# A decoder layer on one core: VectorE's picks, decay products and group norms in another order within a channel tile, the low-rank product one place later

**Trace summary.** The page is one execution under the profiler, slowest core; times in us unless marked ns, Lnnn a source line. Parts: engine busy times, 40 slices in busy tenths (PEclk is TensorE's granted clock), DMA queues, the critical chain, the costliest instruction groups (busy, mean ns, idle before and its releaser), DMA issues.

```text
span 2401.4 us, 35542 instructions
## 1 busy us (share of the span) xinstructions
PE 2175.7 (91%) x11660; PEld 1576.9 (66%) x11661; DVE 965.1 (40%) x3159; ACT 578.5 (24%) x1738; POOL 382.4 (16%) x536
## 2 busy tenths in 40 slices
PE   5877998999899989998999899989998996899998
PEld 3555766777677766776777667767776774455554
DVE  0344344434453444344534443445344333222222
ACT  2121232212222322232223222322232232111111
POOL 0220121022112210221022102210221000111211
PEclk8978998989899989998999899989998998899999
DMA  8201100111011101110111011101100501433333
GB/s 300 70 18 44 37 35 1 45 62 36 1 45 62 36 1 46 62 36 1 45 62 36 1 46 62 36 1 45 53 1 1 231 20 50 140 61 61 63 66 60
DMA packets 34224, 124.82 MB, mean 52 GB/s; under 512 B 6221, under 2 KB 6861, under 8 KB 27566
## 3 DMA queue, kind: packets, MB, share of 16 engines
q1 hardware_dynamic: 25454, 99.36, 11.8%
q0 software_dynamic: 8320, 18.94, 4.2%
q10 hardware_dynamic: 288, 4.46, 0.5%
HBM read 97.23 MB, written 25.51 MB: 51 GB/s over the span
## 4 chain that ended last, share of the span: by engine, by line
PE 80%; DVE 10%; issue 4%; DMA 1%; ACT 1%; POOL 1%; SPq 0%; DVEq 0%; POOLq 0%; ACTq 0%
PE ps L462 36%; PE ps L840 7%; PE ps L821 5%; PE ps L822 5%; PE ps L812 4%; PE ps L601 4%; PE ps L528 3%; PE ps L828 2%; PE ps L641 2%; PE ps L558 2%; DVE space L1259 2%; DVE space L1261 2%; PE ps L559 2%; DVE space L1333 2%; PE ps L573 1%
## 5 line engine op out<-in xcount | busy, mean ns | idle before, releaser
L462 PE MATMUL ps<-space 128*128 128x256 f32 (+7 forms) x4720 | 1023.3, 357 | 47.7 <-DMA space<-in_ctxT 15.6
L462 PEld LDWEIGHTS ps<-space 128*128 128x128 f32 (+2 forms) x4720 | 734.7, 193 | 259.9 <-issue 121.3
L1104 ACT ACTIVATE space<-space 128x256 f32<-128x256 f32 x256 | 130.0, 508 | 715.4 <-DVE space L1339 704.6
L1339 DVE CUSTOM_DVE_ANT_0 space<-ps,space 128x256 f32<-128x256 f32 x256 | 108.3, 423 | 474.8 <-PE ps L822 463.4
L1333 DVE TENSOR_TENSOR space<-ps,space 128x256 f32<-128x256 f32 x256 | 108.3, 423 | 454.3 <-PE ps L812 453.3
L840 PE MATMUL ps<-space 128*128 128x512 f32 x512 | 284.6, 640 | 0.5 <-ACT space L1115 0.4
L821 PE MATMUL ps<-space 128*128 128x256 f32 x512 | 177.8, 432 | 12.2 <-issue 5.9
L822 PE MATMUL ps<-space 128*128 128x256 f32 x512 | 168.0, 413 | 0.0
L1609 POOL TENSOR_SCALAR space<-space 128x1 f32<-128x1 f32 (+1 forms) x80 | 20.7, 259 | 883.9 <-DVE space L1272 482.6
L1634 POOL TENSOR_TENSOR space<-space 128x1024 f32<-128x1024 f32 x40 | 86.8, 2172 | 464.2 <-DVE space L1225 464.2
L1115 ACT COPY space<-ps 128x128 f32<-128x128 f32 x256 | 67.9, 265 | 370.2 <-PE ps L462 370.2
(11 more groups left out here) (167 smaller groups left out, 2265.8 us busy)
## 6 DMA issues: line engine op xcount, KB each, us to landing
space<-in_w_experts SPq DMA_DIRECT2D x6, 2176.0 KB, 21.7
space<-routed_tokens SPq DMA_DIRECT2D x42, 258.0 KB, 2.6
space<-in_wk SPq DMA_DIRECT2D x8, 1024.0 KB, 4.8
space<-in_wv SPq DMA_DIRECT2D x8, 1024.0 KB, 5.8
space<-in_wr SPq DMA_DIRECT2D x8, 1024.0 KB, 4.7
space<-in_x SPq DMA_DIRECT2D x16, 512.0 KB, 3.6
space<-in_wg SPq DMA_DIRECT2D x8, 1024.0 KB, 5.6
space<-in_wo SPq DMA_DIRECT2D x8, 1024.0 KB, 4.8
```

What stands on the lines that cost most here:

```text
L462: last = mm(dst, a, b, start=(n == 0), stop=(n == len(pairs) - 1))
L1104: fn(prob[u % 2], prob[u % 2], ACT.Exp, bias=negmax[:, u % 4:u % 4 + 1], scale=-1.0, accum_out=psumr[:, u % 4:u % 4 + 1]).then_inc(s["exp_ ...
L1339: nc.vector.tensor_tensor_reduce(out=prob[u % 2], in0=ps[:, score_bank(u, alone), 0:T], in1=bias[p][:, u // XH, :], scale=-1.0, scalar=BIG ...
```

**Old kernel.**

| what | before |
|---|---|
| time, median of three runs | 2403.37 us |
| profiled execution, its time and its span | 2403.22 us, 2401.4 us |
| TensorE busy | 2175.7 us (91%) |
| VectorE busy | 965.1 us (40%) |
| ScalarE busy, GpSimd busy | 578.5 us (24%), 382.4 us (16%) |
| share of the chain that ended last on TensorE, on VectorE | 80%, 10% |
| granted TensorE clock over the span | 0.94 |
| granted clock from 1065 to 1090 us, about one channel tile | 0.89 |
| decay products (L1247), 7 in a tile | 364 ns each |
| picks (L1259 and L1261), three of each in a tile | 726 and 727 ns each |
| group norm (L1280), 4 in a tile | 390 ns each |

**Computes.**

```python
def reference(x, ctx_2048, itok, ...):
    x = x + attn(layernorm(x))            # the recurrence below
    x = x + xattn(layernorm(x), ctx_2048, itok)   # 16 heads, window of 9 keys, softmax
    x = x + moe(layernorm(x))             # 8 experts, the best 2 of each token

def attn(hidden):
    xx = shifted - hidden
    z = tanh((hidden + xx * time_maa_x) @ time_maa_w1)    # the low-rank product
    mix = einsum('btfd,fdc->fbtc', z, time_maa_w2)
    xw, xk, xv, xr, xg = hidden + xx * (time_maa_f + mix_f)
    r, k, v, g = xr @ W_r.T, xk @ W_k.T, xv @ W_v.T, silu(xg @ W_g.T)
    w = exp(-exp(tanh(xw @ time_decay_w1) @ time_decay_w2 + time_decay))
    # per head of 64: S = k v^T + w * S ; out = r (u * k v^T + S_before)
    out = group_norm(scan(r, k, v, w, u)) * ln_gamma + ln_beta
    return (out * g) @ W_o.T
```

**Change tried.** VectorE's pieces of a channel tile are put in another order. Before: statistics of the last tile in slot 0; first pick, norm of the last tile and second pick in slot 1; decay products of the next tile and third pick in slot 2. After: statistics and norm in slot 0; first and second pick in slot 1; third pick and decay products in slot 2, the third pick ahead of the query product and the division of that slot. Apart from this the low-rank product moves from the end of slot 2 and the first place of slot 3 to the first and second place of slot 3 on TensorE, and its tanh on ScalarE to the third place of slot 3.

```diff
@@ -677,7 +677,7 @@
                 if u == 0:
                     latent_columns(n)
                 elif u == 3:
-                    low_rank(n, 1)
+                    low_rank(n, 0)
                 elif u == 5:
                     pe.wait_ge(s["z_ready"], n + 1)
                     pe.wait_ge(s["kr_ready"], n + 1)
@@ -722,6 +722,8 @@
                     latent_rows(n)
                 elif u == 1:
                     hidden_transposes(n)
+                elif u == 3:
+                    low_rank(n, 1)
                 elif u == 6:
                     decay_low_rank(n)
                 elif u == 7:
@@ -770,8 +772,6 @@
                     return
                 if u == 1:
                     rotary_keys(n, m)
-                elif u == 2:
-                    low_rank(n, 0)
                 elif u == 5:
                     if r is not None:
                         pe.wait_ge(s["route_link"], r * 10 + 1)
@@ -1060,9 +1060,7 @@
             def front_b(n, r, m, u):
                 if n is None:
                     return
-                if u == 3:
-                    squash_low_rank(n)
-                elif u == 7:
+                if u == 7:
                     bank_out(kT, n, 0, 3, "k_mm", "k_ready")
                 elif u == 8:
                     bank_out(kT, n, 1, 2, "k_mm", "k_ready")
@@ -1082,6 +1080,8 @@
                     latents(n, m)
                 elif u == 1:
                     take_transposed(n, "h_transposed", hT[:, :, 1:T + 1], "h_ready")
+                elif u == 3:
+                    squash_low_rank(n)
                 elif u == 6:
                     squash_decay(n)
                 elif u == 9:
@@ -1280,16 +1280,23 @@
                     last = ts(rows, rows, gmv[:, k % 2, 2 * c:2 * c + 1], grstd[:, k % 2, c:c + 1], ALU.subtract, ALU.mult)
                 last.then_inc(s["o_normed"], 1)
 
-            def gram_piece(n, j):
-                k, q = divmod(j, 9)
-                if q in (2, 4, 6):
-                    pick_near(n, k, q // 2 - 1)
-                elif q == 5 and k + 1 < KT:
+            def gram_first(n, u):
+                k, q = divmod(u - GRAMS_FROM, 3)
+                if q == 0 and k >= 1:
+                    group_stats(n, k - 1)
+                elif q == 1:
+                    pick_near(n, k, 0)
+                elif q == 2:
+                    pick_near(n, k, 2)
+
+            def gram_second(n, u):
+                k, q = divmod(u - GRAMS_FROM, 3)
+                if q == 0 and k >= 1:
+                    group_norm(n, k - 1)
+                elif q == 1:
+                    pick_near(n, k, 1)
+                elif q == 2 and k + 1 < KT:
                     decay_queries(n, k + 1)
-                elif q == 1 and k >= 1:
-                    group_stats(n, k - 1)
-                elif q == 3 and k >= 1:
-                    group_norm(n, k - 1)
 
             def gate_output(n, ks):
                 for k in ks:
@@ -1478,10 +1485,10 @@
                     gate(n, 0, 3)
                 elif u == 14:
                     gate(n, 1, 2)
-                elif GRAMS_FROM < u <= GRAMS_TO:
-                    gram_piece(n, 3 * (u - GRAMS_FROM) - 1)
-                    if u == GRAMS_TO:
-                        group_stats(n, KT - 1)
+                elif GRAMS_FROM < u < GRAMS_TO:
+                    gram_first(n, u)
+                elif u == GRAMS_TO:
+                    group_stats(n, KT - 1)
                 elif u == 27:
                     gate_output(n, (0, 1))
                 elif u == 28:
@@ -1520,8 +1527,7 @@
                 elif u == 13:
                     decay_queries(n, 0)
                 elif GRAMS_FROM <= u < GRAMS_TO:
-                    gram_piece(n, 3 * (u - GRAMS_FROM))
-                    gram_piece(n, 3 * (u - GRAMS_FROM) + 1)
+                    gram_second(n, u)
                 elif u == 26:
                     group_norm(n, KT - 1)
                 elif u == 27:
```

**Estimate beforehand.** The prediction took TensorE to bound the kernel (91% busy, 80% of the chain of waits). 80 us of waits and 40 us of clock summed to 120 us, giving 2285 us, range 2245 to 2335.

**Effect.** The kernel now needs 5.3% less time.

After the change the kernel took 2276.79 us (median of four runs, 2272.62 to 2281.04) against 2403.05 us before in the same comparison: ratio 0.9465, 95% interval 0.9441 to 0.9488, 126 us less. The span of the profiled execution fell from 2401.4 to 2270.8 us, by 130.6 us.

What follows compares the result with a forecast made beforehand.

Steps and rivals of the forecast that it cites:

- the third pick's place: Channel tiles: the values' 2.1 us wait for VectorE's third pick goes in 28 of 32 tiles, 59 us.
- the decay products: VectorE, slot 2: 1.50 us ahead of the third pick; moved, they end some 1 us before the next Gram product.
- The norm's place: VectorE: 1.74 us group norm ahead of the second pick; moving it saves about half of near Gram products' 24.0 us.
- The low-rank product: TensorE: some 2 us of other work ahead exceeds its mean 1.4 us wait; some 9 of 11.2 us go.
- The clock: TensorE behind the values' wait: half rate for some 6 us, about 3 us lost; half of 28 tiles recover 40 us.
- the sum: Whole kernel: 80 us of waits and 40 us of clock, 120 us saved.
- The feared cost: Delayed query product, division and decay products reach the path: 112 us against 80 saved, 2435 us; slower had chance 0.02.

**Why the prediction held, and where its terms were wrong.**

**The main cause is the third pick's place.** In a channel tile TensorE's product with the values waits for VectorE's third pick. Before, the decay products of the next tile, the query product of the slot and the division stood between the row maximum and that pick; the values waited 2.1 us, 68.0 us in all. With the pick moved right behind the row maximum, the decay products put into its old place, and nothing else changed, the wait was 8.8 us in all and the time 2288.23 us, 0.9509 of before (0.9485 to 0.9533); the whole change has 0.9465.

**What had held the pick: not the decay products.** The forecast named the 1.50 us of decay products as what stood ahead of the third pick. That reading of the trace was wrong. It did no harm, since the change moves the pick ahead of the query product too, and the forecast's times put it right behind the row maximum. In the kernel before, VectorE was done with the decay products and then stood idle for another 0.76 to 0.79 us, because the query product (L1333) waited for TensorE's query matmuls (L812); the first line below is from the traced tile. The fourth tile of a sequence has no next tile and so no decay products: there VectorE stood idle 2.48 us ahead of the query product, and the values (L613) waited 2.08 us all the same (the other lines):

```profile
1081.78 0.42 DVE L1333 TENSOR_TENSOR space<-ps,space 128x256 f32<-128x256 f32 x1 [0.79 <-PE ps L812]
...
1129.04 0.42 DVE L1333 TENSOR_TENSOR space<-ps,space 128x256 f32<-128x256 f32 x1 [2.48 <-PE ps L812]
...
1129.88 0.72 DVE L1259 COPY_PREDICATED space<-space,ps 128x512 f32<-128x512 uint8 x1
...
1131.53 0.44 PE L613 MATMUL ps<-space 128*128 128x64 f32 x2 [2.08 <-DVE space L1261]
```

So it is in all seven later sequences: the pick came late because it stood behind a query product that was itself waiting for TensorE. By these rows, moving only the decay products behind the pick would have won nothing; that was not run.

**The size of that term was right.** The forecast took 28 of the 32 tiles, 59 us, since four belong to a first sequence without heads to hide behind. The wait fell by 59.2 us, and the first sequence took 222.93 us before and 222.94 us after. The decay products, now last in the slot, end 1.15 us ahead of the Gram product that wants them; some 1 us had been reckoned.

**The norm's place: right, and small.** The forecast moved the group norm out from ahead of the second pick; about half of the near Gram products' 24.0 us was to go, and 11.9 us went. These are fourteen waits of 0.85 us, two tiles of each later sequence: the tiles in which the norm ran beside GpSimd's products and took 1.74 us. With the norm moved alone the kernel took 2385.97 us, 0.9907 of before (0.9878 to 0.9936), and the values still waited 68.3 us for the third pick.

**The low-rank product: wrong.** The forecast gave its move 9 us, because some 2 us of other work came to lie ahead of a product that waited 1.4 us. The step that failed is that this other work, the scores, was taken as free to start. It was not: the scores need VectorE's query product, and that stands on VectorE right behind the very instructions (the mixed input, L1212) that the low-rank product waited for. So TensorE waits 1.55 us for the query product where it waited 1.21 us for L1212 (one sequence of each kernel). Over the kernel the two waits together were 15.1 us and became 17.4 us. With the low-rank product put back and VectorE's new order kept, the kernel took 2275.12 us, 0.9464 of before (0.9424 to 0.9504), where the whole change has 0.9465: no gain that can be measured.

**The clock: right mechanism, mis-sized.** The forecast had TensorE run at half rate behind the values' wait, some 3 us lost in a tile, and took the fall to go in half of the 28 tiles: 40 us. TensorE's busy time for the same 11660 records fell by 66.5 us. The fall went in all 28 tiles and had cost less in each: in the seven Gram stretches busy time fell by 45.4 us, 1.6 us a tile, and the granted clock went from 0.92 (0.94 in one) to 1.00. Another 11.4 us came from the stretches right behind five of them, of which nothing had been reckoned. That the waits caused the fall was shown by keeping them and filling them with matmuls whose result nobody reads: 656 more records, the same pick still deciding when the values start, clock 1.00 in the Gram stretch, and 2337.22 us, 0.9707 of before (0.9684 to 0.973). The Trainium skill, in TensorE: Matmul & The Clock Gate, Part 1: The HAM clock gate, says that a gate sets the clock by how busy the engine has recently been. The filled waits agree: 0.92 without and 1.00 with them.

**Why the sum held.** About 80 us of waits were forecast to go, and the terms named fell by 79.5 us, but new waits took part of that back, above all the scores' 10.7 us; idle time fell by 64.1 us. The clock gave 26 us more than reckoned. Two errors of opposite sign left 2285 us forecast for 2276.79 us measured; that it came so close is in part luck.

**The feared cost did not come.** The third pick now stands ahead of the query product and the division of its slot, and the decay products stand at the end of the slot; that was named as the way to a slower kernel. With VectorE's new order alone, the scores' wait for the query product was 3.9 us, as before the change; it rose to 14.6 us only with the low-rank move.

What stays open: in the stretch ahead of the Gram tiles the granted clock is 0.98 in five of six sequences after the change (one has 1.00), and was 0.92 to 0.98 in three of six before. Why it falls there is not shown; over the six sequences the stretch cost no more after the change (602.0 us) than before (604.5 us).

**What to carry to other kernels.**

On an in-order engine that feeds the bottleneck, put first what the bottleneck waits for next, above all ahead of anything that itself waits for the bottleneck (here the query product); work for a later tile follows. When several pieces stand ahead of the late one, look in the trace which of them was waiting: the longest (here the decay products) need not be the one that costs. Before counting a wait as hidden by other work, look whether that work waits for the same engine. A wait of TensorE costs more than its length if the clock falls behind it, so compare busy times of equal work as well as idle times.

**What the runs showed of the hardware that was not expected.**

- Waits of 2.1 us, once in 21 to 26 us, were followed by matmuls at half rate: the same two head output matmuls took 1.92 us behind the wait, and 1.02 us where the wait was gone or filled. The near Gram products' shorter waits (0.86 us at most in the later sequences) were not followed by a fall: with the third pick's place alone changed they were all still there, and the Gram stretch had clock 1.00; with the norm's place alone changed those of 0.85 us were gone, the 2.1 us waits stayed, and it had 0.94. Useless work on TensorE in its waits made the kernel 71 us faster, and 10 us of that came in the stretch of the first sequence, where the granted clock went from 0.82 to 0.90.
- The group norm itself became cheaper by its new place: 390 ns each before, 309 ns after. In the tile traced before it took 1.74 us for four while GpSimd worked on its own products (3.04 us from 1075.48); after, beside no such work, 0.98 us. In the kernel before, the fourteen norms that ran beside such products took 1.73 to 1.74 us and the other eighteen 0.97 to 0.98 us, among them those in the same place of the slot in the fourth tile of each sequence. VectorE was busy 955.1 us for 965.1 us.
